# A batched self-attention and dense recommender: second dense layer in three split passes over two steps, value weights in two shared buffers, embeddings transposed one step later

**Profile.** One profiled execution on the slowest core, in us unless ns is written; L12 is line 12 of the kernel. 1 busy time (PEld: TensorE's weight loads), 2 busy tenths in 40 slices (PEclk: granted clock), 3 DMA queues, 4 the chain that ended last, 5 costly groups with the idle time before them and its releaser, 6 DMA issues.

```text
span 1976.6 us, 99830 instructions
## 1 busy us (share of the span) xinstructions
PE 1859.0 (94%) x44096; PEld 1623.5 (82%) x44096; DVE 1613.4 (82%) x2939; ACT 1345.1 (68%) x3257; POOL 1018.8 (52%) x952
## 2 busy tenths in 40 slices
PE   1799999999999999999999999999999999999998
PEld 0588878888888888888888888888888888888887
DVE  5677877888788887978788888888879888797987
ACT  2566766767677676767676777677767767676765
POOL 7664554555556565555555556555554655554000
PEclk9999999999999999999999999999999999999999
DMA  5111111111111111111111111111111111111000
GB/s 158 32 29 28 32 27 30 28 32 31 28 33 28 33 29 29 32 28 33 29 31 32 28 32 30 32 31 29 32 30 32 29 30 30 30 30 28 21 18 18
DMA packets 57847, 64.38 MB, mean 33 GB/s; under 512 B 21560, under 2 KB 44808, under 8 KB 57416
## 3 DMA queue, kind: packets, MB, share of 16 engines
q1 hardware_dynamic: 37448, 37.51, 6.4%
q0 software_dynamic: 19968, 20.49, 5.0%
HBM read 27.24 MB, written 0.01 MB: 14 GB/s over the span
## 4 chain that ended last, share of the span: by engine, by line
PE 79%; DMA 5%; issue 4%; POOL 3%; DVE 1%; ACT 0%; POOLq 0%; SPq 0%; DVEq 0%
PE SV L516 18%; PE Ob L533 12%; PE X L502 12%; PE X L495 6%; DMA emb<-L_rec_emb_table,idx_t 5%; PE X L497 5%; PE X L496 5%; PE Mb L471 3%; PE Mb L472 3%; PE Mb L473 3%; PE X L463 3%; PE Ob L495 2%; PE Ob L496 2%; PE Ob L497 2%; POOL emb L396 2%
## 5 line engine op out<-in xcount | busy, mean ns | idle before, releaser
L396 POOL DMA_INDIRECT emb<-L_rec_emb_table,idx_t x624 | 774.0, 1240 | 646.8 <-PE Ob L533 302.8
L780 DVE TENSOR_REDUCE den<-sd 103x20 f32<-103x780 f32 (+1 forms) x288 | 293.1, 1018 | 185.9 <-ACT sd L652 184.6
L516 PE MATMUL SV<-yv,xs 64*39 64x142 f32 x12288 | 432.0, 284 | 1.3 <-ACT v_sb L656 1.3
L785 DVE TENSOR_TENSOR pn<-sd,rd 103x780 f32<-103x780 f32 (+1 forms) x288 | 301.2, 1046 | 123.2 <-PE X L502 118.9
L516 PEld LDWEIGHTS SV<-yv,xs 64*39 64x39 f32 x12288 | 349.7, 112 | 30.8 <-ACT yv L647 2.2
L597 ACT COPY embT<-X 128x128 f32<-128x128 f32 x300 | 74.9, 267 | 405.5 <-PE X L463 405.5
L665 ACT COPY pt<-X 103x468 f32<-103x468 f32 x576 | 268.3, 513 | 97.2 <-PE X L502 95.4
L502 PEld LDWEIGHTS X<-closed_up,pn 103*103 103x103 f32 x3072 | 325.9, 171 | 8.8 <-ACT yv L647 0.3
L502 PE MATMUL X<-closed_up,pn 103*103 103x103 f32 x3072 | 327.8, 254 | 0.1
L533 PEld LDWEIGHTS Ob<-pt,v_sb 39*32 39x32 f32 x12288 | 260.5, 106 | 75.4 <-issue 74.2
L760 DVE TENSOR_REDUCE mx<-SV 103x12 f32<-103x468 f32 x576 | 315.8, 583 | 5.4 <-PE SV L516 4.3
(11 more groups left out here) (82 smaller groups left out, 2561.8 us busy)
## 6 DMA issues: line engine op xcount, KB each, us to landing
v_x<-v_sb SPq DMA_DIRECT2D x384, 48.8 KB
v_x<-v_sb SPq DMA_DIRECT2D x192, 58.5 KB
emb<-L_rec_emb_table,idx_t POOLq DMA_INDIRECT x624, 2.8
xs<-L_rec_W SPq DMA_DIRECT2D x19, 256.0 KB, 3.3
w<-L_rec_W SPq DMA_DIRECT2D x1, 512.0 KB, 4.2
idx_in<-r_X SPq DMA_DIRECT2D x1, 312.0 KB, 3.7
b_b<-L_rec_b SPq DMA_DIRECT2D x1, 256.0 KB, 4.4
b_b<-L_rec_b SPq DMA_DIRECT2D x1, 128.0 KB, 4.7
```

Of the source, the lines that this page charges most:

```text
L396: nc.gpsimd.indirect_dma_start(out=emb[:, n % ER, f % 2 * D:(f % 2 + 1) * D], out_offset=None, in_=table, in_offset=bass.IndirectOffsetOnA ...
L516: last = nc.tensor.matmul(SV[64 * b:64 * b + F, at:at + YR], x_pair(u, e, p), yv[64 * e:64 * e + D, l, p, :], start=True, stop=True, skip_ ...
L780: nc.vector.tensor_reduce(den[:, 0:n], pe_sb[:, 0:n], AX.X, ALU.add).then_inc(den_ready, 1)
L785: nc.vector.tensor_tensor(pn[:, 0:n, :, 0:F], pe_sb[:, 0:n], rd[:, 0:n, :, None].to_broadcast([KR, n, H, F]), ALU.mult).then_inc(pn_ready, 1)
```

**Starting point.**

- median of 3 runs: 1975.08 us (1970.12 to 1980.85)
- profiled execution: 1978.4 us, span 1976.6 us
- mean granted TensorE clock: 0.992
- PE (TensorE) busy: 1859.0 us, 94%
- DVE (VectorE) busy: 1613.4 us, 82%
- ACT (ScalarE) busy: 1345.1 us, 68%
- POOL (GpSimd) busy: 1018.8 us, 52%

**Task.**

```python
def _mhsa(x, Wq, Wk, Wv, Wr):
    B, n, D = x.shape
    dh = D // HEADS
    q = (x @ Wq).reshape(B, n, HEADS, dh)
    k = (x @ Wk).reshape(B, n, HEADS, dh)
    v = (x @ Wv).reshape(B, n, HEADS, dh)
    attn = jax.nn.softmax(jnp.einsum('bihd,bjhd->bhij', q, k), axis=-1)
    out = jnp.einsum('bhij,bjhd->bihd', attn, v).reshape(B, n, D)
    return jax.nn.relu(out + x @ Wr)

embed_x = emb_table[X + offsets[None, :]]     # (2048, 39, 64)
att = embed_x
for i in range(3):
    att = _mhsa(att, WQ[i], WK[i], WV[i], WR[i])
att_output = jax.nn.relu(att.reshape(B, 2496) @ Wlin)
h = jax.nn.relu(embed_x.reshape(B, 2496) @ W1 + b1)
h = jax.nn.relu(h @ W2 + b2)
dnn_output = jax.nn.relu(h @ W3 + b3)
return jax.nn.sigmoid(att_output + dnn_output)
```

**Patch.** The second dense layer's operands are split into high and low parts, as the first layer's are: three passes for each of its four chunks of 128, two chunks in each of two steps. For this the second layer's weights are split once at the start, and VectorE computes the low part of the transposed activations. The first layer's chunks now begin and end within the tile's own steps, the last one a step earlier than before. The values' weights move into a tile of their own, and yv becomes two buffers that the layers use in turn; ScalarE refills the weights in them, a third of a buffer at a time, in three steps of six. Embeddings are transposed two steps after the gathers were issued, not one. The ring of transposed chunks has 24 slots, not 28.

```diff
     ER = 10
-    RE = 28
+    RE = 24
     HF = H * F
...
-    CHUNKS_AT = [1, 1, 1, 2, 1, 1, 2, 1, 1, 2, 1, 1, 2, 1, 1]
+    CHUNKS_AT = [1, 2, 1, 2, 1, 2, 1, 2, 1, 1, 2, 1, 2, 1]
     H1T_AT = len(CHUNKS_AT)
-    L2_AT = H1T_AT + 1
+    L2_AT = H1T_AT + 2
+    L2_PARTS = [range(0, KC // 2), range(KC // 2, KC)]
+    L2_LAST = L2_AT + len(L2_PARTS) - 1
     CONVERT_AHEAD = 2
...
+    WV_PARTS = [slice(0, 4), slice(4, 8), slice(8, 12)]
+    WV_AT = [1, 2, 3]
     SUM_AT = 1
...
         for n in range(FC):
-            ready = first + next(i for i, done in enumerate(gathered) if done >= min(2 * n + 2, F)) + 1
+            ready = first + next(i for i, done in enumerate(gathered) if done >= min(2 * n + 2, F)) + 2
             if n > 0:
...
         t, ts = s // NU, s % NU
-        if s == -1 or ts == NU - 1:
-            return (t + 1, [0]) if t + 1 < TILES else (t, [])
         if t < TILES and ts < len(CHUNKS_AT):
-            done = 1 + sum(CHUNKS_AT[:ts])
+            done = sum(CHUNKS_AT[:ts])
             return t, list(range(done, done + CHUNKS_AT[ts]))
...
         w1_lo = sb("w1_lo", [128, FC, N1], F32R)
-        w2 = sb("w2", [128, KC, N2])
+        w2_hi = sb("w2_hi", [128, KC, N2], F32R)
+        w2_lo = sb("w2_lo", [128, KC, N2], F32R)
         b1_b = sb("b1_b", [128, N1])
...
         w_all = xs[:, 0, 0:L * (3 * 128 + D)].rearrange("q (l c) -> q l c", l=L)
-        yv = sb("yv", [128, L, G, YR])
+        w2_in = xs[:, 0, L * (3 * 128 + D):L * (3 * 128 + D) + KC * N2].rearrange("q (c n) -> q c n", n=N2)
+        wv = sb("wv", [128, L, D])
+        yv = sb("yv", [128, 2, G, YR])
         v_sb = sb("v_sb", [KR, VS, H, G, DH])
...
         h1 = sb("h1", [128, N1])
-        h1T = h1[:].rearrange("q (k b) -> q k b", b=128)
+        h1T_hi = sb("h1T_hi", [128, KC, 128], F32R)
+        h1T_lo = sb("h1T_lo", [128, KC, 128], F32R)
         h2 = sb("h2", [128, N2])
...
                     sp.dma_start(w_all[lo:lo + D, l, 256 + lo:256 + lo + D], WR[l]).then_inc(ld_w, 16)
-                    sp.dma_start(w_all[lo:lo + D, l, 384:384 + D], WV[l]).then_inc(ld_w, 16)
+                    sp.dma_start(wv[lo:lo + D, l, :], WV[l]).then_inc(ld_w, 16)
             for e in range(2):
                 sp.dma_start(wl_in[:, e, :], Wlin.rearrange("(f d) o -> f (d o)", f=F)).then_inc(ld_w, 16)
-            sp.dma_start(w2[:], W2.rearrange("(c p) n -> p c n", p=128)).then_inc(ld_d, 16)
+            sp.dma_start(w2_in, W2.rearrange("(c p) n -> p c n", p=128)).then_inc(ld_d, 16)
             sp.dma_start(b1_b[:], b1[None, :].to_broadcast([128, N1])).then_inc(ld_d, 16)
...
                     last.then_inc(h1T_ps, 1)
-                elif ts == L2_AT:
-                    pe.wait_ge(h1T_ready, t + 1)
-                    for c in range(KC):
-                        last = nc.tensor.matmul(Mb[:, 0:N2], h1T[:, c, :], w2[:, c, :], start=(c == 0), stop=(c == KC - 1))
-                    last.then_inc(l2_ps, 1)
+                elif L2_AT <= ts <= L2_LAST:
+                    pe.wait_ge(h1T_lo_ready, t + 1)
+                    for c in L2_PARTS[ts - L2_AT]:
+                        nc.tensor.matmul(Mb[:, 0:N2], h1T_lo[:, c, :], w2_hi[:, c, :], start=(c == 0), stop=False)
+                        nc.tensor.matmul(Mb[:, 0:N2], h1T_hi[:, c, :], w2_lo[:, c, :], start=False, stop=False)
+                        last = nc.tensor.matmul(Mb[:, 0:N2], h1T_hi[:, c, :], w2_hi[:, c, :], start=False, stop=(c == KC - 1))
+                    if ts == L2_LAST:
+                        last.then_inc(l2_ps, 1)
...
-                l = layer_of(u)
+                at_least(pe, wv_ready, max(u // UL - 1, 0) * len(WV_PARTS))
                 for j in range(2):
...
                             last = nc.tensor.matmul(SV[64 * b:64 * b + F, at:at + YR], x_pair(u, e, p),
-                                                    yv[64 * e:64 * e + D, l, p, :],
+                                                    yv[64 * e:64 * e + D, u // UL % 2, p, :],
                                                     start=True, stop=True, skip_group_check=True)
...
             pe.wait_ge(w1_lo_ready, FC)
-            first_layer(0, 0)
+            pe.wait_ge(w2_lo_ready, 1)
...
+            def value_weights(s):
+
+                b = s // UL + 1
+                if b > 1 and b * UL < TOTAL and s % UL in WV_AT:
+                    act.wait_ge(sv_ps, 2 * (b - 1) * UL)
+                    part = WV_PARTS[WV_AT.index(s % UL)]
+                    nc.scalar.copy(yv[:, b % 2, part, HF:YR],
+                                   wv[:, b % L:b % L + 1, :].to_broadcast([128, part.stop - part.start, D])
+                                   ).then_inc(wv_ready, 1)
+
             act.wait_ge(weights_ready, 1)
+            act.wait_ge(ld_d, LD_D)
+            nc.scalar.copy(w2_hi[:], w2_in).then_inc(w2_hi_ready, 1)
             for k in range(NB):
...
                 if k == 0:
-                    for n in range(CONVERT_AHEAD + 1):
+                    for n in range(sum(CHUNKS_AT[:CONVERT_AHEAD])):
                         convert_high(0, n)
...
                         act.wait_ge(y_ps, 2 * s + 2 - h)
-                        nc.scalar.copy(yv[:, layer_of(s), 0:pairs_of(s), h * F:(h + 1) * F],
+                        nc.scalar.copy(yv[:, s // UL % 2, 0:pairs_of(s), h * F:(h + 1) * F],
                                        XB[h][:, cols(s)].rearrange("q (p f) -> q p f", f=F)).then_inc(y_ready, 1)
...
                     act.wait_ge(h1T_ps, t + 1)
-                    nc.scalar.activation(h1T.rearrange("q k b -> q (k b)"), Mb[:], ACTF.Relu).then_inc(h1T_ready, 1)
+                    nc.scalar.activation(h1T_hi[:].rearrange("q k b -> q (k b)"), Mb[:], ACTF.Relu).then_inc(h1T_hi_ready, 1)
                 u = s - PV_AT
...
                     convert_high(converted_at(s)[0], n)
+                if s < TOTAL:
+                    value_weights(s)
             act.wait_ge(fin_pe, 2)
...
             nc.vector.tensor_copy(red[0:D, 2 * L * D:4 * L * D], X0[0:D, 0:2 * L * D]).then_inc(pre_dve, 1)
-            for l in range(L):
-                nc.vector.tensor_copy(yv[:, l, :, HF:YR], w_all[:, l:l + 1, 384:384 + D].to_broadcast([128, G, D]))
+            for l in range(2):
+                nc.vector.tensor_copy(yv[:, l, :, HF:YR], wv[:, l:l + 1, :].to_broadcast([128, G, D]))
             dve.wait_ge(pre_pe, 2)
...
             dve.wait_ge(ld_d, LD_D)
+            dve.wait_ge(w2_hi_ready, 1)
+            nc.vector.tensor_tensor(w2_lo[:], w2_in, w2_hi[:], ALU.subtract).then_inc(w2_lo_ready, 1)
+            dve.wait_ge(w2_lo_ready, 1)
...
                 if k == 0:
-                    for n in range(CONVERT_AHEAD + 1):
+                    for n in range(sum(CHUNKS_AT[:CONVERT_AHEAD])):
                         convert_low(0, n)
...
                     convert_low(converted_at(s)[0], n)
+                if ts == H1T_AT:
+                    dve.wait_ge(h1T_hi_ready, t + 1)
+                    nc.vector.scalar_tensor_tensor(out=h1T_lo[:].rearrange("q k b -> q (k b)"), in0=Mb[:], scalar=0.0,
+                                                   in1=h1T_hi[:].rearrange("q k b -> q (k b)"),
+                                                   op0=ALU.max, op1=ALU.subtract).then_inc(h1T_lo_ready, 1)
                 u = s - NEW_AT
...
                     nc.vector.tensor_tensor(h1[:], Mb[:], b1_b[:], ALU.add).then_inc(h1_ready, 1)
-                if ts == L2_AT - 1:
+                if ts == L2_LAST - 1:
                     dve.wait_ge(l2_ps, t + 1)
```

More of the change, by code:

```diff
@@ L209, in autoint @@
         h1T_ps = sem("h1T_ps")
-        h1T_ready = sem("h1T_ready")
+        h1T_hi_ready = sem("h1T_hi_ready")
+        h1T_lo_ready = sem("h1T_lo_ready")
+        w2_hi_ready = sem("w2_hi_ready")
+        w2_lo_ready = sem("w2_lo_ready")
+        wv_ready = sem("wv_ready")
         l2_ps = sem("l2_ps")
```

**Effect.** Run time went down by 0.82%.

The changed kernel takes 1958.59 us (median of 4 runs, 1957.87 to 1960.16) against 1973.3 us for the kernel before, 14.7 us less. The ratio is 0.9918 with a 95% interval of [0.9889, 0.9946], which is 16 us less, between 11 and 22. The profiled execution took 1958.07 us, its span is 1956.3 us, against 1976.6 us before.

A forecast was written before the change was run, and what follows sets the result against it. TensorE, busy 94% of the span, was taken to bound the kernel. Savings of 29 - 5 + 3 + 5 = 32 us gave 1944 us, range 1930 to 1966, with chances of 0.82 faster, 0.13 same and 0.05 slower.

The forecast's parts named there:

- the waits for the gathers would go: TensorE's 29.3 us of waits ahead of the embedding transposes: almost all to go, as each gather gets 6.7 us more.
- the waits also cost clock: TensorE's stalls may lower the granted clock, 0.62 from 299 to 304 us, slowing a second layer; 3 us counted as gain.
- 5 us would come back at the attention outputs: About 5 of the 29 us saved at the embedding transposes return as TensorE waits at the attention outputs.
- the second layer would gain 5 us: Second layer: 8 passes in about 1.8 us become 12 in 1.5 us, 0.3 us less in each of 16 tiles.
- the added work falls on engines with room: ScalarE's 138 copies, some 50 us, and VectorE's 16 subtractions of 0.7 us fit beside their waits of 405 and 185 us.
- the smaller ring is harmless: The smaller ring of transposed chunks still lets conversions run ahead; no time was counted for it.
- a late last shuffle: Later transposes delay a tile's last shuffle; gathers and next operands slip 2 us in each of 16 tiles: 2005 us.

**Why the prediction held in direction and range, and missed in its sum.**

**The main cause.** The kernel became 14.7 us faster because embeddings are transposed a step later. That line alone, put into the kernel before, took 1943.26 us against 1974.35 us, 31 us less (25 us by the ratio of 0.9871 [0.9827, 0.9916]), and TensorE's waits at the embedding transposes fell from 29.3 us to 1.0 us. The rest of the change took back 15 us of it by the medians, so that all together takes 1958.59 us. The forecast time of 1944 us, 32 us saved, is thus close to what the one line does alone, and more than twice what the whole change does; that the time still lies in the forecast range is owed to the range's width and not to the sum.

**That the waits for the gathers would go: right, with its size.** The longest wait was 2.7 us and a step is some 6.6 us, and with one step more 1.1 us of the 29.3 us of waits was left.

**That the waits also cost clock, counted at 3 us: seen in the profiled execution, and not borne out by the runs as a whole.** In the trace before, TensorE ran at 1.2 GHz in seven spells inside the loop, 27.3 us in sum. Five of them began in a wait of 1.1 us or more at these transposes or within 2 us of its end, and the other two behind stalls of 1.5 and 1.3 us in the attention outputs. At half the clock they cost at most half of 27.3 us, 13.7 us (an estimate). In the trace after, the only spell begins at 1940.2 us, near the end. But executions differ. The share of the clock that was not granted, times the time, estimates what the clock can have cost: on average 10.9 us in 12 runs of the kernel before (granted clock 0.992 to 0.997), 4.4 us in four runs with the later transposes alone (0.997 to 0.998), and 10.3 us in four runs of the full change (0.994 to 0.996). So the later transposes alone give clock back, some 6 us by this estimate, and the full change did not keep it in its runs. That can be a part of the 15 us; why its clock is lower is not shown.

**That 5 us would come back at the attention outputs, whose cause the change was said to leave alone: too small, the term that failed most.** These waits went from 25.5 us to 40.8 us, by 15 us. They are TensorE's instruction fetch: every stall of over 0.5 us in the traces before and after ends at a border of 256 instructions, 1.4 us (median) after the block's packet has landed. From 70 to 1900 us they are 24.6 us before, 32.2 us with the later transposes alone, 38.1 us in the full change, and 27.7 and 28.5 us in two runs with all of the change but dense work in every step. Taking the gathers away left them at 33.5 us, and nearly all late fetches at their places, so the gathers are not what makes the fetches late. What does, and why the kernels differ between 28 and 38 us, is not settled; each of these changes also moves the borders to other instructions.

**That the second layer would gain 5 us: right in sign, mis-sized by a reading.** The twelve new passes take 1.43 us a tile, from the first to the start of the work behind them, as forecast (1.5 us). The eight old ones were counted at about 1.8 us, near the 1.89 us that the timeline of the kernel before gives up to the end of the last pass; but that end overlaps the next product, which starts 1.53 us after the first pass at 175.07 us:

```profile
176.60 0.53 PE L495 MATMUL Ob<-x_lo,w_hi 128*128 128x390 f32 x1
```

Counted alike, 1.54 us becomes 1.43 us, 1.8 us in 16 tiles. With the later transposes alone the layer took 25.3 us in steps 3 to 285 and in the full change 23.1 us. The 32.4 us of the trace before is the clock: five of its tiles took 2.5 to 3.1 us, and with the later transposes alone none did.

**What the sum left out: the dense work is a filler.** The change moves the first layer's end and the hidden layer's transposes a step earlier, and so leaves one step of each tile without dense work. There TensorE reaches the softmax transposes before ScalarE has emptied the bank that they write. The timeline of the kernel after shows it in such a step (start us, us), between the first six and the last four transposes:

```profile
164.60 0.71 PE L515 MATMUL X<-closed_up,pn 103*103 103x103 f32 x6
165.48 0.61 PE L515 MATMUL X<-closed_up,pn 103*103 103x103 f32 x4 [0.17 <-ACT yv L672]
```

A transposition follows the last after 0.09 us otherwise; here 0.88 us pass between the first and the seventh, where six intervals take 0.55 us. In steps 3 to 285 the softmax transposes took 361.3 us against 352.1 us with the later transposes alone, 9.2 us more, of which 6.8 us in the step without dense work and 2.0 us in the step ahead of it, and the attention outputs 4.6 us more. Two runs with all of the change but dense work in every step brought both back, to 353 us and 310 us. These runs took 1954.42 and 1951.39 us on a chip where the kernel before took 1981.31 us (ratios 0.9867 [0.9824, 0.9910] and 0.9839 [0.9798, 0.9879]); they did not go clearly below the later transposes alone (0.9871), as TensorE then waits 10.7 and 8.3 us for VectorE's subtraction that makes the low half of the hidden layer. The step left free pays for that subtraction.

**The rest of the 15 us lies at the two ends, and is not shown to be the change's.** The loop's third step ends its work 2.2 us later than with the later transposes alone (83.3 us against 81.1 us); but with the gathers of later tiles or the refill of value weights left out, which leaves the start as it is, that point came at 81.5 and 81.6 us. From the end of step 285, the full change takes 3.2 us more, with TensorE's clock lower: it falls to 1.2 GHz 15.6 us behind that step, and 21.1 us behind it with the later transposes alone. These are the last 37 us of the kernel after, and then of the kernel with the later transposes alone (window, us, busy us of PE, PEld, DVE, ACT and POOL, granted clock, DMA share, GB/s):

```profile
1920.00:1957.00 37.00, 28.58 (x702) 25.76 (x700) 24.13 (x44) 17.38 (x36) 0.00 (x0) 0.77 0.06 15
```

```profile
1904.00:1941.00 37.00, 28.07 (x751) 25.10 (x737) 25.76 (x48) 18.52 (x38) 0.00 (x0) 0.90 0.05 15
```

In the profiled spans (1956.3 and 1940.5 us) this adds up: 10.3 us in steps 3 to 285, 2.2 us ahead of them and 3.2 us behind, 15.7 of 15.8 us.

**That the added work falls on engines with room: right for ScalarE, not for VectorE's latency.** Without the 138 copies of value weights the kernel took 1954.4 us, 4 us less by the medians with intervals that overlap, and the waits stayed. For the 16 subtractions TensorE does not wait as they are placed; with dense work in every step it waits 8.3 to 10.7 us for them.

**That the smaller ring is harmless: true only beside the later transposes.** With the transposes early and all else of the change the kernel took 2061.33 us: TensorE waited 71.0 us for ScalarE's copies into the ring of 24, and these for VectorE's conversion of the chunk that lay in the slot, which ended 0.08 us (median) ahead of them.

**The way to a slower kernel that was named, a late last shuffle, did not come.** From 70 to 1940 us in the kernel after, TensorE waits once for the low part of the products' operands that a late shuffle would hold up, for 1.1 us.

**What to carry to other kernels.**

A wait for a transfer at the head of a step can be worth its full length, and more where the clock falls behind it. Moving the consumer one step later is a one-line change to try alone first: here it took 31 us off by itself (29 us of waits), and the larger change around it kept 14.7 us. Work that fills the time in which another engine empties a buffer is not free to move: before shortening it or shifting it to another step, ask what the step that loses it will wait for. Where an engine stops inside a burst of tiny instructions with no releaser in the profile, count its instructions: in this kernel the stops came at one fixed number modulo 256, behind packets of the instruction queue, and that showed the fetch. Fewer instructions in the burst are the thing to try; no run here did.

**What the runs showed of the hardware.**

That TensorE stands still for instructions in a kernel with no branches in its loop was not expected. A block of 256 instructions takes 1.0 to 1.1 us (medians) to come as one packet, and where TensorE stands still for it, it goes on 1.4 us after it. From 70 to 1900 us the packet starts 0.85 to 0.9 us (medians) after TensorE has passed the border before, a few times already ahead of it, and at the latest 4.4 us behind it in the kernel before and 5.0 us in the kernel after. Late ones (over 2 us) came 19 times before and 35 times after. They occurred when the border fell into the products, the dense layers' passes or the last 29 instructions of the attention outputs, or at a semaphore wait, and never in these two traces when it fell into the softmax transposes or the scores.
